# FFN bias added to the residual tile by GpSimd instead of by a one-row matmul (macaron block: FFN, gated delta rule, FFN)

## What was changed

`c_fbias` becomes a tile of 128 rows (the bias broadcast by its load, in bf16), halved once by GpSimd. After GpSimd's norm has read the residual tile, or for the later norms any engine's, GpSimd adds the halved bias to that tile in place (`pool_bias`, f32 128x1024), one tile behind its norms. VectorE's add of the FFN's half waits for it. The one-row matmul that opened each of the 64 half banks goes, with its row of ones.

```diff
 def pe_ffn_half(e, m, s, f, i, half, bank):
-    e.matmul(m.pp[bank], m.ones[:], m.c_fbias[:, half * 512:half * 512 + 512], start=True, stop=False)
     for j in range(8):
         w = ((m.wR, m.wN), (m.wI, m.wR))[half][j // 4]
         mm = e.matmul(m.pp[bank], m.xTt[i % 2][:, j * 128:(j + 1) * 128],
-                      w[:, (j % 4) * 512:(j % 4) * 512 + 512], start=False, stop=(j == 7))
+                      w[:, (j % 4) * 512:(j % 4) * 512 + 512], start=(j == 0), stop=(j == 7))
     mm.then_inc(s.ffT[f], 1)
@@ def dve_ffn_add
     e.wait_ge(s.ffT[f], 2 * i + half + 1)
+    e.wait_ge(s.biasP[f], i + 1)
     e.scalar_tensor_tensor(r[:, cols], m.pp[bank], 0.5, r[:, cols], ALU.mult,
                            ALU.add).then_inc(s.ffV[f], 1)
@@
+def pool_bias(e, m, s, f, i):
+    r = m.Rt[i % (NRE if f else NRA)]
+    e.wait_ge(s.halved, 1)
+    e.wait_ge(s.nrm[2 * f], i + 1)
+    e.tensor_add(r[:], r[:], m.c_fbias[:]).then_inc(s.biasP[f], 1)
@@ def pool_front
-    e.dma_start(out=m.c_fbias[:], in_=m.fbias).then_inc(s.bias, 16)
+    e.dma_start(out=m.c_fbias[:], in_=m.fbias.broadcast_to((128, D))).then_inc(s.bias, 16)
...
     pool_norm(e, m, s, 0, 0)
     pool_norm(e, m, s, 0, 1)
+    e.wait_ge(s.bias, 16)
+    e.tensor_scalar_mul(m.c_fbias[:], m.c_fbias[:], 0.5).then_inc(s.halved, 1)
+    pool_bias(e, m, s, 0, 0)
     for i in range(NTT):
         if i > 0:
             pool_nmr(e, m, s, 1, i - 1)
...
         if i + 2 < NTT:
             pool_norm(e, m, s, 0, i + 2)
+        if i + 1 < NTT:
+            pool_bias(e, m, s, 0, i + 1)
         if i < 12:
             pool_first_weights(e, m, s, i)
@@ def pool_m_products
-    pool_behind(e, m, s, behind(sl, "N0 N1 N2"))
+    pool_behind(e, m, s, behind(sl, "N0 B0 N1 B1 N2 B2"))
@@ def pool_invert
     if sl > 0:
         e.wait_ge(s.iT[4], SLAB * sl)
+    pool_behind(e, m, s, behind(sl, "B3"))
     e.wait_ge(s.sV, at(S_V, sl, "yb") if sl == 0 else done(S_V, sl + 1))
@@ def pool_chain
-            pool_behind(e, m, s, trailing(NORMED.get(ch, "")))
+            pool_behind(e, m, s, trailing(BIASED.get(ch, "")))
@@ def gpsimd_program
-    pool_behind(e, m, s, trailing("N15"))
+    pool_behind(e, m, s, trailing("B14 N15 B15"))
@@
+BIASED = {27: "N12", 28: "B12", 29: "N13", 30: "B13", 31: "N14"}
```

More of the change, by code:

```diff
@@ L27 @@
 NRA, NRE = 8, 4
-ZEROS = 10
+ZEROS = 9
 CONSTS = 16 * 10
@@ L152, in __init__ @@
         self.lnP = [a("ln%d_bias_pool" % k) for k in range(3)]
+        self.biasP = [a("ffn%d_bias_added_pool" % f) for f in range(2)]
+        self.halved = a("ffn_bias_halved_pool")
         self.nrm = [a("ln%d_normed" % k) for k in range(3)]
@@ L284, in sbuf @@
         self.c_i64d = sb("ci64d", (128, 64), BF16)
-        self.c_fbias = sb("cfbias", (1, D), BF16)
-        self.ones = sb("ones", (1, 128), BF16)
+        self.c_fbias = sb("cfbias", (128, D), BF16)
         self.c_gbw = sb("cgbw", (128, 8 * 48), BF16)
@@ L481, in pe_front @@
     e.wait_ge(s.zero, ZEROS)
-    e.wait_ge(s.bias, 16)
     e.wait_ge(s.fwV, 8)
@@ L1142, in vector_program @@
     e.memset(m.resetm[:], 1.0).then_inc(s.zero, 1)
-    e.memset(m.ones[:], 1.0).then_inc(s.zero, 1)
-    e.wait_ge(s.zero, 7)
+    e.wait_ge(s.zero, 6)
     e.memset(m.resetm[:].rearrange("p (c t) -> p c t", t=64)[:, :, 0], 0.0).then_inc(s.zero, 1)
@@ L1563, in pool_behind @@
                 pool_nmr(e, m, s, 2, p)
+        elif kind == "B":
+            pool_bias(e, m, s, 1, p)
 def pool_off_blocks(e, m, s, sl, chunks):
```

## What the kernel has to compute

```python
def _L0_ffn_ref(x, G1_R, G2_R, G1_I, G2_I, bias_real, bias_imag):
    W_real = _unfold_tt(G1_R, G2_R)          # 512 x 512
    W_imag = _unfold_tt(G1_I, G2_I)
    x_real, x_imag = jnp.split(x, 2, axis=-1)
    out_real = x_real @ W_real.T - x_imag @ W_imag.T + bias_real
    out_imag = x_real @ W_imag.T + x_imag @ W_real.T + bias_imag
    return jnp.concatenate([out_real, out_imag], axis=-1)

# x is (8, 2048, 1024)
x = x + 0.5 * _L0_ffn_ref(_layernorm(x), ...)
x = x + _L0_attn_ref(_layernorm(x), ...)     # q, k, v projections, causal convolution,
                                             # gated delta rule, output projection
x = x + 0.5 * _L0_ffn_ref(_layernorm(x), ...)
```

## Baseline

| of the profiled execution | |
|---|---|
| its own time; span of the slowest core | 805.91 us; 804.3 us (all cores 789.0 to 804.3) |
| busy share: TensorE, VectorE, ScalarE, GpSimd | 82%, 68%, 46%, 31% (252.0 us) |
| granted TensorE clock, mean of the cores | 0.918 to 0.933 |
| one-row matmul L457 x64 | 384 ns median, first at 22.1 us, last at 798.3 us |
| FFN matmuls L460 | 512 of 128x512, 395 to 404 ns each; 9.1% of the chain that ended last |
| chain that ended last, by engine | PE 47%, DVE 16%, issue 12%, DMA 10%, ACT 5%, POOL 3% |
| VectorE's wait ahead of L939 for GpSimd's edge columns | 13.8 us in all, in the front |
| GpSimd's norms L1438 x25 | 29.7 us, 1189 ns each |

### Its profile

The page is one execution under the profiler, slowest core; times in us unless marked ns, Lnnn a source line. Parts: engine busy times, 40 slices in busy tenths (PEclk is TensorE's granted clock), DMA queues, the critical chain, the costliest instruction groups (busy, mean ns, idle before and its releaser), DMA issues.

```text
span 804.3 us, 25113 instructions; the slowest of 8 cores (789.0 to 804.3 us)
## 1 busy us (share of the span) xinstructions
PE 663.4 (82%) x9136; PEld 342.8 (43%) x9136; DVE 546.6 (68%) x916; ACT 367.2 (46%) x716; POOL 252.0 (31%) x380
## 2 busy tenths in 40 slices
PE   3569899886897999689889897988989887577896
PEld 3224444332434555244345453433555443245452
DVE  5066688677589859676879498577976985623453
ACT  2147667643545644244356453434654443234232
POOL 2034332022316335231352241404524412280210
PEclk9879999998569999899999999989999998878899
DMA  8169999682206345314272822233546211152101
GB/s 224 61 132 237 224 263 275 245 250 65 32 28 83 108 96 119 113 17 122 38 123 73 259 65 97 17 118 44 130 137 208 80 12 22 32 80 103 55 29 78
DMA packets 141863, 90.33 MB, mean 112 GB/s; under 512 B 109780, under 2 KB 114052, under 8 KB 140774
## 3 DMA queue, kind: packets, MB, share of 16 engines
q1 hardware_dynamic: 111840, 79.18, 34.6%
q0 software_dynamic: 4560, 8.77, 7.5%
q10 hardware_dynamic: 25344, 0.79, 1.8%
HBM read 67.52 MB, written 32.05 MB: 124 GB/s over the span
## 4 chain that ended last, share of the span: by engine, by line
PE 47%; DVE 16%; issue 12%; DMA 10%; SPq 5%; ACT 5%; POOL 3%; ACTq 2%; DVEq 1%; POOLq 0%
PE ps L542 10%; PE ps L460 9%; PE ps L766 6%; DVE lnst L873 3%; DMA cmoff<-moff 3%; PE ps L644 2%; DVE cacc L939 2%; DMA scr_m<-ma 2%; SPq L1703 2%; DMA sst<-scr_m 2%; PE ps L637 2%; DMA xy<-scr_t 2%; PE ps L695 2%; PE ps L726 2%; PE ps L457 2%
## 5 line engine op out<-in xcount | busy, mean ns | idle before, releaser
L542 PE MATMUL ps<-x2s,wring 128*128 128x512 bf16 x400 | 99.0, 395 | 0.0
L1428 POOL TENSOR_SCALAR lncol<-lncol 128x1 f32<-128x1 f32 x48 | 13.5, 281 | 258.2 <-ACT lncol L1163 257.9
L939 DVE SCALAR_TENSOR_TENSOR cacc<-ps,cconvw,cacc 128x510 f32<-128x510 f32 x96 | 71.2, 742 | 27.1 <-POOL cacc L1533 13.8
L873 DVE BATCH_NORM_STATS2 lnst<-R 128x6 f32<-128x512 f32 x96 | 63.7, 685 | 30.3 <-DMA cmoff<-moff 22.4
L948 DVE SCALAR_TENSOR_TENSOR cacc<-ps,cconvw,cacc 128x511 f32<-128x511 f32 x96 | 71.7, 747 | 8.1 <-issue 0.3
L766 PE MATMUL ps<-wring,oT 128*128 128x512 bf16 x256 | 65.5, 401 | 11.1 <-DVE vst L964 5.6
L904 DVE SCALAR_TENSOR_TENSOR R<-ps,R 128x512 f32<-128x512 f32 x64 | 43.7, 684 | 45.1 <-PE ps L460 44.9
L1231 ACT ACTIVATE cacc<-ps,cconvb,cconvw 128x509 f32<-128x509 f32 x96 | 74.2, 773 | 0.0
L460 PE MATMUL ps<-wR,xTt 128*128 128x512 bf16 x256 | 70.5, 400 | 0.0
L1291 ACT ACTIVATE ex<-ps 128x512 f32<-128x512 f32 x64 | 34.8, 595 | 60.7 <-PE ps L637 60.4
L554 PE MATMUL ps<-x2s,wring 128*128 128x512 bf16 x240 | 60.2, 380 | 0.9 <-DVE vst L964 0.6
(11 more groups left out here) (144 smaller groups left out, 1365.2 us busy)
## 6 DMA issues: line engine op xcount, KB each, us to landing
wring<-scr_w SPq DMA_DIRECT2D x96, 256.0 KB, 4.3
R<-x SPq DMA_DIRECT2D x16, 512.0 KB, 10.4
scr_r<-R SPq DMA_DIRECT2D x16, 512.0 KB, 6.4
R<-scr_r SPq DMA_DIRECT2D x16, 512.0 KB, 6.3
out<-R SPq DMA_DIRECT2D x16, 512.0 KB, 5.7
scr_x2t<-x2b SPq DMA_DIRECT2D x3, 1024.0 KB, 5.9
x2s<-scr_x2t SPq DMA_DIRECT2D x3, 1024.0 KB, 6.4
wring<-wk POOLq DMA_DIRECT2D x4, 512.0 KB, 8.7
```

The costliest lines, as they stand in the source:

```text
L542: mm = e.matmul(m.pp[tile_bank(sl, n)], slot[:, j * 128:(j + 1) * 128], m.x2s[:, j * 512:(j + 1) * 512], start=(j == 0), stop=(j == 7))
L873: e.bn_stats(st[:, 6 * half:6 * half + 6], r[:, 512 * half:512 * half + 512]).then_inc(s.lnV[k], 1)
L939: e.scalar_tensor_tensor(acc[:, 2:512], ps[:, 0:510], m.convw(1, n), acc[:, 2:512], ALU.mult, ALU.add).then_inc(s.cv1, 1)
```

## Forecast, written ahead of the run

Bound taken: TensorE's matmuls early in the front and in the M, P and last stages, a VectorE, ScalarE and GpSimd loop from 100 to 155 us. Sum: 807.7 - 8 (removal) + 2.5 (loop) = 802 us, 8 in 10 between 794 and 811.

## Timing with the edit

Run time went up by 0.77%.

The kernel after the change takes 815.36 us (811.73 to 821.29 in 7 runs), against 807.74 us: ratio 1.0077, 95% interval 1.0044 to 1.0111. It is 0.8% slower, 6.2 us by the ratio (3.6 to 9.0) and 7.6 us by the medians, where 802 us was forecast. In some executions, whatever the kernel, cores of one die show a lower granted clock and take longer; each ratio leaves those out and compares with executions of the kernel before from the same series (median 810.3 us beside the first four experiments, 807.8 us beside the last), so it can differ from the quotient of two printed times.

What follows compares the result with a forecast made beforehand.

Steps and rivals of the forecast that it cites:

- Who limits the early front: Early front: TensorE's matmuls carry the chain; GpSimd's 5.1 to 5.4 us a tile against 5.7 may eat the gain.
- The loss from 100 to 155 us: Loop of VectorE, ScalarE and GpSimd: add makes GpSimd's column 0.5 to 0.7 us late in four or five iterations, 2 to 3 us.
- The gain of the removal: All 64 halves: one-row matmul gone, 0.32 us each, 20 us, at most 12 on the chain, 8 us taken.
- The adds of the second FFN hide: GpSimd is idle nearly everywhere and each add, about 2.3 us, comes a tile ahead of its reader.
- The other side: Front: every tile waits for GpSimd, 0.7 us for 16 tiles, 11 us; end returns 3; 816 us. Slower by over 1%: 0.13.

Runs made afterwards that it cites:

- the first four experiments: Whole change with add ahead of norm, 807.82 us; no matmuls and no add, 804.94; change in second FFN alone, 805.92; in first FFN alone, 824.09.
- the last: Kernel before, with two idle GpSimd adds of 128x512 in bf16 in the front where the change has its add: 819.62 us, ratio 1.0128.

## Review

### Why the prediction was wrong

The forecast was 802 us with a range of 794 to 811; measured were 815.36 us. The change took a one-row matmul out of each of the 64 FFN halves and gave GpSimd 32 adds of the bias to the residual tile instead. The main cause: in the front (the part up to the last add of the first FFN), for the first tiles most of all, GpSimd and ScalarE release each other in a loop that already set the pace, and the 2.13 us add was put inside it. GpSimd makes a small column, ScalarE norms with it, copies the transposed tile and makes the reciprocal root for GpSimd's next column; then GpSimd norms, issues a weight load and is at the first column again. The loop went from 5.71 to 7.77 us a tile, the front from 107.9 to 120.4 us. With the add exchanged with the norm that it followed, so that it fell into GpSimd's wait for ScalarE, the loop took 5.66 us and the front 109.4 us, with the same work on every engine; and the kernel before, given 2.2 us of idle GpSimd adds at that place and nothing else of the change, had a front of 121.1 us and was 1.3% slower.

- **Who limits the early front** (the step that failed). The prediction took TensorE, since the chain of waits ran through its matmuls there, and set GpSimd's 5.1 to 5.4 us of work a tile against the period of 5.7: "may eat the gain". Its sum has no term for these tiles; they cost 9.0 of the 12.5 us. The comparison counts GpSimd's work only (after the change 4.8 of the 7.77 us of a tile). Inside each period GpSimd also waits 2.94 us for a ScalarE that was started by GpSimd's own previous column, and this wait was the same 2.94 us after the add had been put elsewhere in the loop. Column 0.27, wait 2.94, column 0.27, gap 0.24, norm 1.19 and load issue 0.74 already fill 5.65 of the 5.71 us. With the one-row matmuls out and no add in their place the loop still took 5.65 us while TensorE waited about 1 us a tile, and the front took 107.4 us, 0.5 less than before: TensorE's work was a near tie, not what held these tiles.
- **The loss from 100 to 155 us** (right in kind, too large). It named 0.5 to 0.7 us for each of the four or five tiles that still issue a weight load, 2 to 3 us, and room enough behind. Measured: 7.78 us a tile with the issue and 7.40 without, against 7.41 before; so 0.37 us each, and 1.0 us in all. The add was shorter than estimated, 2.13 us for 2.3.
- **The gain of the removal** (mechanism right, size too large). It took 0.32 us for a half and 8 us in all. A half at the end gave back 0.37 us, but fewer halves were on the path than it took: without matmuls and adds the front gained 0.5 us at most, and the last 32.5 us became 30.1 or 30.2 with every kernel whose second FFN had lost its one-row matmuls. With the change in the second FFN alone the kernel took 0.9929 of before (0.9893 to 0.9964), about 5.7 us less; with no bias at all 0.9933 (0.9905 to 0.9961), 5.4 us. Where the 2.5 us or so lie that the front and the end leave over was not seen.
- **The adds of the second FFN hide** (right). The kernel with the change in the second FFN alone (0.9929) is as fast as the one with no bias at all (0.9933).
- **The other side** (right in its engine, wrong in its chance). The strongest way against was GpSimd as the engine that every tile waits for, at 0.7 us a tile and 816 us in all. The total is near, the make-up is not: 2.06 us a tile in the early front, 0.37 in the later tiles with a load, nothing in those behind them. That this total lies within 1 us of the measured one is luck. The prediction gave slower by over 1% a chance of 0.13 and the range ended at 811. The rows to settle it, one period of GpSimd's timeline between 57 and 72 us, were not among those it rested on; its rows were of the stretch from 100 us, where the column waits 1.90 us for its data and the loop has that much slack.

Left open: the middle, from the last add of the first FFN to the last scaling of the state, came out between 614.5 and 619.2 us as the difference of medians, less than the spread of the cores in each single execution (609.1 to 620.5 us before), so one profile of each kernel can't settle what a change does there. It may be why the change in the first FFN alone (1.0187, 1.0131 to 1.0244) and the idle adds (1.0128, 1.0088 to 1.0168) differ though their fronts are alike (120.7 and 121.1 us); the intervals overlap, and this was not shown.

### What to carry to other kernels

Before giving work to an engine that is 31% busy, follow one period of its program where the work will stand: an operation with no wait in front of it, behind a stretch in which the engine waited for an engine that it had itself released, may be in a loop that sets the pace. If it is, each microsecond added there costs about a microsecond (here 2.06 us a tile for an add of 2.13). Put such work right ahead of the engine's own wait; here the exchange of two statements turned 12.5 us of loss in the front into 1.5. The chain of waits named only one of two near-tied paths, and in the kernel before a TensorE busy for 40.8 of the 48 us from 42 to 90 us was no proof that TensorE held the stretch.

### What the runs showed of the hardware

A GpSimd add of 128x1024 with f32 and bf16 operands took 2131 ns, 2.08 ns a column, less than the 2.26 ns a column of the 64x512 subtraction of the same types (1158 ns). Two adds of 128x512 with inputs and output in bf16 took 2.22 us together, so they were no faster. Neither kind slowed VectorE's add of an FFN half: it took 685 ns on average with either of them and 684 in the kernel before.
